# Last stage of a decoder block: a second bank for the expert product, a later wait for the bias row, and another order of two additions

## The chip, the cores and the metric

The kernel runs on one core of a Trainium2 chip. The metric is the device time of one execution in microseconds (us). Of the kernel before, three timed runs are shown: 1370.61, 1376.01 and 1378.86 us, median 1376.01. One more execution was taken with the hardware profiler, and all rows below come from it.

## The reference, cut to what matters

The block has three layers on x of shape (4, 1024, 512), each behind a layer norm: a gated convolution with an MLP, a cross attention to 64 keys per batch, and a mixture of experts with one shared weight matrix. Only the last stage of the kernel is touched; it computes the attention and the experts.

```python
x = x + attn(layernorm(x))                  # stages before
x = x + xattn(layernorm(x), ctx, mask)      # last stage
x = x + ffn(layernorm(x), Wg, We, be)       # last stage

# ffn: every token goes to its best of E=8 experts, cap = 4096/8 tokens each
probs = softmax(h @ Wg); best = argmax(probs); gate = probs[best]
locations = cumsum(one_hot(best)) - 1       # place of the token at its expert
kept = locations < cap
out = gate * kept * (h @ We + be)           # be is one row of 512
```

So the expert part of a token is `gate*kept` times the sum of a product with We and the row be. The kernel adds the two terms to x separately: `gate*kept*(h@We)` from PSUM and `gate*kept*be` made on GpSimd.

## The kernel before

Each engine has its own instruction stream, written out by hand in program order, and engines are tied together by semaphores alone: `wait_ge` ahead of an instruction, `then_inc` behind it. An engine runs its stream strictly in order, so an instruction that waits holds back all that stands behind it on that engine. SyncE (SP) issues all DMAs.

The last stage (`b_sp`, `b_pe`, `b_act`, `b_pool`, `b_dve`) works on 32 row blocks of 128 tokens by 512 (4 batches of 8). It is a software pipeline: `steps` runs 40 steps, and in step n a row block is in each of these places: the layer norm ahead of attention and bo (l = n-2), its transpose (t = n-3), scores and exponentials (s = n-4), the product with the values and the residual (p = n-6), the transpose for the router and the products with Wg and We (w = n-7), the gated sum and the output (y = n-8). The first 8 steps and the last 8 are written out; the 24 between run in a loop. The rows of the first half batch of l and t come from the stage before, so those two are computed here only from row block 4 on.

Order in a step, on each engine, and the lines of it that matter:

- TensorE: transposes of the attention weights ex of p (L1205), transpose of xn2 of t (L1209), score product of s (L1221), transpose of xn3 of w (L1225), LOC, two small matmuls that count a token's place at its expert, for y (L1229, L1230), value product of p (L1238), router product R of w, 8 columns (L1247), expert product of w, twelve matmuls of 128x512 (L1249). Products are recorded under the helper's lines L67 to L69, transposes under L1188. Ahead of the expert product stands `at_least(pe, y_done, w)` (L1248): it waits until the gated sum of the row block before has read the one bank.
- VectorE: low part of prT for p (L1392), statistics of l (L1380 to L1387), low part of x2T for t (L1392), masked scores sc and their extremum mx for s (L1415, L1419), low part of x3T for w (L1392); for y the reciprocal rden (L1424), kv and kept (L1427), gf (L1432), gk (L1433), the gated product added to the rows, xs (L1438); for p the residual x2 (L1443) and its statistics; for w the router's maximum, eqp, pm and oh (L1449 to L1461); for s ri and rw (L1465, L1469).
- ScalarE: high parts of prT, x2T and x3T (L1273), the normalised rows xn2 of l (L1267), eight exponentials of s (L1292), e8 and its sum den of w (L1300), the normalised rows xn3 of p (L1267).
- GpSimd: mask bias of t (L1326), layer norm factors rs and nb of l (L1316, L1318), bo added to the rows of l (L1338); for y the row be scaled by gf, gbe (L1342), added to the rows (L1347), and seen, the running count (L1349); factors of p; ex times rw of s (L1355).
- SP: the output DMA of y (L1174), and behind it the load of a new row block into the same slot of the ring xr (L1177). At the head of the stage it issues, in this order, Wg, be and We (L1166 to L1168), behind the store and load of the rows x1 that the stage before ends with (L688, L690).

Before its first step GpSimd waits for be, for the mask (`c_mask`, from L1366 on VectorE) and for small constants (L1359 to L1361). All eight banks of PSUM have one use each (L1106): two of them, R_B and LOC_B, hold 8 columns of 512.

Of the kernel before, what the change touches and what calls it, by code (L numbers as in the profile page):

```python
# [62 lines left out]
def product3(pe, out, chunks, start=True, stop=True):  # L63

    last = len(chunks) - 1
    for n, (l_hi, l_lo, r_hi, r_lo) in enumerate(chunks):
        pe.matmul(out, l_hi, r_hi, start=start and n == 0, stop=False)  # L67
        pe.matmul(out, l_hi, r_lo, start=False, stop=False)  # L68
        mm = pe.matmul(out, l_lo, r_hi, start=False, stop=stop and n == last)  # L69
    return mm  # L70


def bass_decoder_kernel(
# [11 lines left out]
    with top:  # L85
# [1017 lines left out]
        e8, den, rden = cb_("e8", [P, E]), cb_("den", [P, 1]), cb_("rden", [P, 1])  # L1103
        kv, kept, gk, gf = cb_("kv", [P, E]), cb_("kept", [P, 1]), cb_("gk", [P, 1]), cb_("gf", [P, 1])

        T2_B, S_B, PT_B, PV_B, T3_B, WE_B, R_B, LOC_B = bank  # L1106
        S_SCALE = 1.0 / (LN_SCALE * W_SCALE)
        PV_SCALE = 1.0 / (PROB_SCALE * W_SCALE)

# [54 lines left out]
        def b_sp(sp):  # L1164
            kn = "(k p) n -> p k n"
            sp.dma_start(wg_raw[:, :, :], Wg.rearrange(kn, p=P)).then_inc(w_landed["wg"], 16)  # L1166
            sp.dma_start(be_row[:, :], be.partition_broadcast(P)).then_inc(w_landed["be"], 16)
            sp.dma_start(we_raw[:, :, :], We.rearrange(kn, p=P)).then_inc(w_landed["we"], 16)  # L1168

            def step(b, k, j):  # L1170
                y = j(Y_AT)
                if real(y):
                    sp.wait_ge(yb_done, y + 1)
                    sp.dma_start(out_v[(b - 1) * BSUBS + k], xr[:, k, :]).then_inc(out_stored[k], 16)  # L1174
                if not isinstance(b, int):
                    sp.wait_ge(out_stored[k], 16 * b)
                    sp.dma_start(xr[:, k, :], x1_dram[b * HALVES + k // SUBS, :, k % SUBS, :])\  # L1177
                      .then_inc(x1_landed[k], 16)


            steps(sp, step, lambda sp: sp.wait_ge(x1_stored, 16 * TILES))
            for n in range(RING):
                sp.wait_ge(out_stored[n], 16 * B)

        def b_pe(pe):
            def transpose4(dst, src, done):
                for c in range(KD):
                    tr = pe.transpose(dst[:, c * P:(c + 1) * P], src[:, c * P:(c + 1) * P], ident[:, :])  # L1188
                tr.then_inc(done, 1)

            def pairs(lhs, rhs, chunks):
                return [(lhs[:, 0, c, :], lhs[:, 1, c, :], rhs[:, 0, c, :], rhs[:, 1, c, :])
                        for c in range(chunks)]

            def batch_of(w, b):
                return w[:, b] if isinstance(b, int) else w[:, bass.ds(b, 1)].rearrange("p b t k n -> p (b t) k n")

            def step(b, k, j):
                p, t, s, w, y = j(PV_AT), j(T2_AT), j(S_AT), j(WE_AT), j(Y_AT)
                if real(p):  # L1200
                    if isinstance(b, int) and p == 0:
                        a_over(pe)
                    pe.wait_ge(pr_done, p + 1)
                    at_least(pe, pt_lo, p)
                    transpose4(PT_B, ex[:, (k - PV_AT) % 4, :, :].rearrange("p h n -> p (h n)"), pt_tr)  # L1205
                if fresh(t):
                    pe.wait_ge(xn2_done, t - AHEAD + 1)
                    at_least(pe, t2_lo, t - AHEAD)
                    transpose4(T2_B, xn2[:, (k - T2_AT) % 2, :], t2_tr)  # L1209
                if real(s):  # L1210
                    sb_ = b if k >= S_AT else b - 1
                    if isinstance(b, int) and s == 0:
                        pe.wait_ge(m_landed[0], 16)
                    if fresh(s):
                        pe.wait_ge(t2_lo, s - AHEAD + 1)
                        rows = x2T[:, (k - S_AT) % 2]
                    else:
                        pe.wait_ge(xt_lo, TILES * SUBS + s + 1)
                        rows = xT[:, :, :, s * P:(s + 1) * P]
                    at_least(pe, sc_done, s)  # L1220
                    product3(pe, S_B[:, :], pairs(rows, batch_of(m_w, sb_), KD)).then_inc(s_done, 1)  # L1221
                if real(w):
                    pe.wait_ge(xn3_done, w + 1)
                    at_least(pe, t3_lo, w)
                    transpose4(T3_B, xn3[:, (k - WE_AT) % 2, :], t3_tr)  # L1225
                if real(y):
                    pe.wait_ge(oh_done, y + 1)
                    pe.wait_ge(seen_done, y + 1)
                    pe.matmul(LOC_B[:, 0:E], tri[:, :], oh[:, (k - Y_AT) % 2, :], start=True, stop=False)  # L1229
                    pe.matmul(LOC_B[:, 0:E], ones_b[:, :], seen[:, :], start=False, stop=True)\  # L1230
                      .then_inc(loc_done, 1)
                if real(p):
                    pb_ = b if k >= PV_AT else b - 1
                    if isinstance(b, int) and p == 0:
                        pe.wait_ge(vw_landed[0], 16)
                    pe.wait_ge(pt_lo, p + 1)
                    at_least(pe, x2_done, p)
                    product3(pe, PV_B[:, :], pairs(prT[:, (k - PV_AT) % 2], batch_of(vw_w, pb_), PAIRS))\  # L1238
                        .then_inc(pv_done, 1)
                if real(w):  # L1240
                    x3 = x3T[:, (k - WE_AT) % 2]
                    if isinstance(b, int) and w == 0:
                        pe.wait_ge(c_lo, 2)
                    pe.wait_ge(t3_lo, w + 1)
                    at_least(pe, eqp_done, w)
                    at_least(pe, den_done, w)
                    product3(pe, R_B[:, 0:E], pairs(x3, wg_w, KD)).then_inc(r_done, 1)  # L1247
                    at_least(pe, y_done, w)  # L1248
                    product3(pe, WE_B[:, :], pairs(x3, we_w, KD)).then_inc(we_done, 1)  # L1249

            def all_loaded(pe):
                pe.wait_ge(m_landed[1], 16 * (B - 1))
                pe.wait_ge(vw_landed[1], 16 * (B - 1))

            steps(pe, step, all_loaded)

        def b_act(act):
# [18 lines left out]
            def step(b, k, j):  # L1276
# [18 lines left out]
                if real(w):  # L1295
                    act.wait_ge(r_done, w + 1)
                    act.wait_ge(nl_done, w + 1)
                    act.wait_ge(eqp_done, w + 1)
                    at_least(act, rden_done, w)
                    act.activation(e8[:, :], R_B[:, 0:E], ACT.Exp, bias=nl[:, :], scale=S_SCALE,  # L1300
                                   accum_out=den[:, :]).then_inc(den_done, 1)
                if real(p):
                    normalise(p, k % 2, xr[:, (k - PV_AT) % RING, :], xn3, rs3, nb3, nb3_done, t3_tr, xn3_done)
# [5 lines left out]
        def b_pool(pool):  # L1309
# [10 lines left out]
            def step(b, k, j):  # L1320
# [11 lines left out]
                if real(l):  # L1332
# [4 lines left out]
                    r = xr[:, (k - LN2_AT) % RING, :]  # L1337
                    pool.tensor_tensor(r, r, bo_row[:, :], ALU.add).then_inc(bo_done, 1)  # L1338
                if real(y):
                    pool.wait_ge(gk_done, y + 1)  # L1340
                    pool.wait_ge(seen_done, y + 1)
                    pool.tensor_tensor(gbe[:, :], be_row[:, :], gf[:, :].to_broadcast([P, D]), ALU.mult)\  # L1342
                        .then_inc(gbe_done, 1)
                    pool.wait_ge(gbe_done, y + 1)
                    pool.wait_ge(y_done, y + 1)
                    r = xr[:, k, :]
                    pool.tensor_tensor(r, r, gbe[:, :], ALU.add).then_inc(yb_done, 1)  # L1347
                    pool.wait_ge(loc_done, y + 1)
# [7 lines left out]
                                       rw[:, (k - S_AT) % 2, :].unsqueeze(2).to_broadcast([P, HEADS, KEYS]),  # L1356
                                       ALU.mult).then_inc(pr_done, 1)

            pool.wait_ge(w_landed["be"], 16)  # L1359
            pool.wait_ge(c_mask, 1)  # L1360
            pool.wait_ge(landed["small"], 16 * SMALL)  # L1361
            steps(pool, step)
# [1 line left out]
        def b_dve(dve):  # L1364
            a_over(dve)
            dve.tensor_scalar(maskb[:, :, :], masku[:, :, :], BIG, -BIG, ALU.mult, ALU.add).then_inc(c_mask, 1)  # L1366
            dve.memset(seen[:, :], 0.0).then_inc(seen_done, 1)

            def split_weights():
                dve.wait_ge(c_hi, 1)  # L1370
# [24 lines left out]
            def step(b, k, j):  # L1395
# [26 lines left out]
                if real(y):  # L1422
# [1 line left out]
                    dve.reciprocal(rden[:, :], den[:, :]).then_inc(rden_done, 1)  # L1424
                    dve.wait_ge(loc_done, y + 1)

                    dve.scalar_tensor_tensor(kv[:, :], LOC_B[:, 0:E], float(CAP), oh[:, (k - Y_AT) % 2, :],  # L1427
                                             ALU.is_le, ALU.mult, accum_out=kept[:, :]).then_inc(kept_done, 1)
                    dve.wait_ge(kept_done, y + 1)
                    dve.wait_ge(rden_done, y + 1)  # L1430
# [3 lines left out]
                       .then_inc(gk_done, 1)  # L1434
                    dve.wait_ge(we_done, y + 1)
                    dve.wait_ge(gk_done, y + 1)  # L1436
                    r = xr[:, k, :]
                    dve.scalar_tensor_tensor(r, WE_B[:, :], gk[:, :], r, ALU.mult, ALU.add).then_inc(y_done, 1)  # L1438
                if real(p):
                    r = xr[:, (k - PV_AT) % RING, :]  # L1440
                    dve.wait_ge(pv_done, p + 1)
# [4 lines left out]
                if real(w):  # L1446

                    dve.wait_ge(r_done, w + 1)
                    dve.tensor_reduce(lm[:, :], R_B[:, 0:E], AX.X, ALU.max).then_inc(lm_done, 1)  # L1449
                    dve.wait_ge(lm_done, w + 1)  # L1450
                    at_least(dve, den_done, w)
                    dve.tensor_scalar(nl[:, :], lm[:, :], -S_SCALE, None, ALU.mult).then_inc(nl_done, 1)
                    dve.scalar_tensor_tensor(eqp[:, :], R_B[:, 0:E], lm[:, :], prio[:, :],
                                             ALU.is_equal, ALU.mult).then_inc(eqp_done, 1)
                    dve.wait_ge(eqp_done, w + 1)
                    dve.tensor_reduce(pm[:, :], eqp[:, :], AX.X, ALU.max).then_inc(pm_done, 1)
# [105 lines left out]
```

## Time and profile before

| | |
|---|---|
| median of the three runs | 1376.01 us |
| profiled execution | 1375.35 us |
| its span, first to last instruction | 1373.5 us |
| busy share of the span: TensorE, VectorE, ScalarE, GpSimd | 96%, 60%, 39%, 36% |
| mean granted clock of TensorE | 0.986 of 2.4 GHz |

The span leaves out a little time around the first and last instruction, so the profiled execution is longer than its span. The busy shares are means over all stages. The last stage starts at about 1022 us and has other shares than the ones before it; the windows and rows that belong to it are shown in the section on rows. Matmuls are pipelined, and their ends in the trace are modelled.

### The profile page before, as it was taken

How to read it: one execution, taken by the hardware profiler on the slowest of the kernel's cores; microseconds unless marked ns; L12 is line 12 of the kernel's file. 1: busy time of each engine (PE TensorE's matmuls, PEld its weight loads, DVE VectorE, ACT ScalarE, POOL GpSimd, SP SyncE). 2: the span in 40 equal slices, each digit the busy share in tenths (PEclk: the TensorE clock that was granted, in tenths of full speed). 3: DMA queues.
4: the chain of work that ended last, by engine and by line, in shares of the span. 5: the costliest groups of instructions: out<-in, count | busy, mean ns of one | idle time of the engine just before them, and what ended most of it. 6: DMA issues, size and time to landing. Idle time of an engine off the chain costs nothing. (4 is left out here: it accounts for less than half of the span.)

```text
span 1373.5 us, 20807 instructions
## 1 busy us (share of the span) xinstructions
PE 1313.7 (96%) x7112; PEld 694.5 (51%) x7112; DVE 823.9 (60%) x2011; ACT 542.1 (39%) x1375; POOL 489.8 (36%) x509
## 2 busy tenths in 40 slices
PE   7889999999999999999999999999985999999996
PEld 5335544554554554455455555555532555555553
DVE  5865742853663584275276347438524888888875
ACT  1554431431432342143143234224314666666652
POOL 1103330440341142034034114204205777777764
PEclk9999999999999999999999999999997999999998
DMA  8870001000100100100000010010511111111111
GB/s 284 260 257 31 1 1 62 1 1 31 32 1 1 62 1 1 63 0 1 33 29 0 1 62 1 0 62 1 235 71 40 40 55 54 53 53 53 50 35 39
DMA packets 33281, 70.73 MB, mean 51 GB/s; under 512 B 4017, under 2 KB 12977, under 8 KB 30257
## 3 DMA queue, kind: packets, MB, share of 16 engines
q1 hardware_dynamic: 33200, 69.65, 14.6%
q8 instruction: 51, 0.84, 0.2%
q14 instruction: 30, 0.24, 0.1%
HBM read 44.48 MB, written 25.17 MB: 51 GB/s over the span
## 5 line engine op out<-in xcount | busy, mean ns | idle before, releaser
L67 PE MATMUL bank<-xT,in_w 128*128 128x512 f16 x512 | 194.0, 379 | 1.7 <-DVE xT L209 1.7
L69 PE MATMUL bank<-xT,in_w 128*128 128x512 f16 x512 | 194.0, 379 | 0.0
L68 PE MATMUL bank<-xT,in_w 128*128 128x512 f16 x512 | 194.0, 379 | 0.0
L1051 POOL TENSOR_TENSOR hsum<-hsum,hh 128x512 f32<-128x512 f32 x56 | 71.3, 1273 | 208.9 <-DVE hh L950 208.9
L1046 POOL TENSOR_TENSOR hsum<-zero,hh 128x512 f32<-128x512 f32 x8 | 10.2, 1272 | 354.4 <-DVE hh L950 354.4
L954 DVE SCALAR_TENSOR_TENSOR hT<-hh,hT 128x512 f16<-128x512 f32 x64 | 77.3, 1208 | 44.5 <-ACT hT L876 44.5
L1292 ACT ACTIVATE ex<-sc,mx 128x64 f32<-128x64 f32 x256 | 85.1, 335 | 34.1 <-DVE mx L1419 33.9
L67 PE MATMUL bank<-hT,conv_fc_w 128*128 128x512 f16 x256 | 97.0, 379 | 0.0
L68 PE MATMUL bank<-hT,conv_fc_w 128*128 128x512 f16 x256 | 97.0, 379 | 0.0
L69 PE MATMUL bank<-hT,conv_fc_w 128*128 128x512 f16 x256 | 97.0, 379 | 0.0
L67 PE MATMUL bank<-out_w,hT 128*128 128x512 f16 x256 | 97.0, 379 | 0.0
L68 PE MATMUL bank<-out_w,hT 128*128 128x512 f16 x256 | 97.0, 379 | 0.0
L69 PE MATMUL bank<-out_w,hT 128*128 128x512 f16 x256 | 97.0, 379 | 0.0
L1054 POOL TENSOR_TENSOR qsum<-qsum,sq 128x512 f32<-128x512 f32 x56 | 96.2, 1718 | 0.0
L876 ACT ACTIVATE hT<-hh 128x512 f16<-128x512 f32 x64 | 40.3, 630 | 138.5 <-DVE hh L950 138.5
L854 ACT ACTIVATE cv<-bank 128x512 f16<-128x512 f32 x64 | 37.3, 582 | 141.9 <-PE bank L69 141.9
L69 PEld LDWEIGHTS bank<-xT,in_w 128*128 128x128 f16 x512 | 50.1, 98 | 60.4
L997 DVE SCALAR_TENSOR_TENSOR xs<-bank,xs 128x512 f32<-128x512 f32 x32 | 22.1, 692 | 97.2 <-PE bank L69 97.2
L67 PEld LDWEIGHTS bank<-xT,in_w 128*128 128x128 f16 x512 | 50.1, 98 | 57.2 <-issue 2.1
L68 PEld LDWEIGHTS bank<-xT,in_w 128*128 128x128 f16 x512 | 50.0, 98 | 55.2
L1338 POOL TENSOR_TENSOR xs<-xs,bo_row 128x512 f32<-128x512 f32 x32 | 40.5, 1265 | 86.5 <-DMA be_row<-in_be_dram 51.9
L67 PE MATMUL bank<-cv,conv_fc_w 128*128 128x257 f16 (+1 forms) x256 | 69.6, 272 | 1.1 <-DVE tails L929 1.1
(232 smaller groups left out, 3214.5 us busy)
## 6 DMA issues: line engine op xcount, KB each, us to landing
xs<-in_x_dram SPq DMA_DIRECT2D x8, 1024.0 KB, 5.2
x_scratch<-xs SPq DMA_DIRECT2D x8, 1024.0 KB, 3.9
out_dram<-xs SPq DMA_DIRECT2D x32, 256.0 KB, 2.0
xs<-x_scratch SPq DMA_DIRECT2D x24, 256.0 KB, 3.1
m_scratch<-raw SPq DMA_DIRECT2D x16, 256.0 KB, 2.7
vw_scratch<-xT SPq DMA_DIRECT2D x16, 256.0 KB, 3.4
in_w<-m_scratch SPq DMA_DIRECT2D x4, 1024.0 KB, 6.9
conv_fc_w<-vw_scratch SPq DMA_DIRECT2D x4, 1024.0 KB, 6.9
```

What stands on the lines that cost most here:

```text
L67: pe.matmul(out, l_hi, r_hi, start=start and n == 0, stop=False)
L68: pe.matmul(out, l_hi, r_lo, start=False, stop=False)
L69: mm = pe.matmul(out, l_lo, r_hi, start=False, stop=stop and n == last)
L854: act.activation(cv[:, g % 2, 0:2, HALO:HALO + HALF], bank[0][:, :].rearrange("p (i q) -> p q i", q=2), ACT.Copy, scale=P_SCALE / (W_SCALE ...
L876: act.activation(hT[:, 0, q, :], hh[:, q % 2, :], ACT.Copy, scale=H_SCALE / (P_SCALE * W_SCALE)).then_inc(h_hi, 1)
L954: dve.scalar_tensor_tensor(hT[:, 1, g, :], hh[:, g % 2, :], H_SCALE / (P_SCALE * W_SCALE), hT[:, 0, g, :], ALU.mult, ALU.subtract).then_in ...
L997: dve.scalar_tensor_tensor(xs[:, half, s, :], bank[OUT_BANK[s]][:, :], 1.0 / (H_SCALE * W_SCALE), xs[:, half, s, :], ALU.mult, ALU.add).th ...
L1046: pool.tensor_tensor(hsum[:, :], zero[:, :], hh[:, 0, :], ALU.add).then_inc(h_sum, 1)
L1051: pool.tensor_tensor(hsum[:, :], hsum[:, :], hh[:, g % 2, :], ALU.add).then_inc(h_sum, 1)
L1054: pool.tensor_tensor(qsum[:, :], qsum[:, :], sq[:, g % 2, :], ALU.add).then_inc(q_sum, 1)
L1292: e = act.activation(ex[:, (k - S_AT) % 4, h, :], sc[:, q, h, :], ACT.Exp, scale=-1.0, bias=mx[:, q, h:h + 1], accum_out=su[:, q, h:h + 1])
L1338: pool.tensor_tensor(r, r, bo_row[:, :], ALU.add).then_inc(bo_done, 1)
```

## The change

Four edits, all in the last stage.

- PSUM: LOC and R share one bank (8 columns each), and the expert product uses the two banks that this leaves, in turn. TensorE's wait ahead of the expert product keeps its text, but `y_done` now starts at 1 (a memset increments it at the head of `b_dve`), so it asks for the gated sum of two row blocks before. As the shared bank must not be written while it is read, TensorE waits for `den_done` ahead of LOC and for `kept_done` ahead of R.
- GpSimd waits for be at its first use, in the step of the first y, and no longer ahead of its first step.
- GpSimd adds gbe to the rows as soon as gbe is there (and xn3, which reads the same rows, is done), and no longer waits for the gated sum. VectorE's gated sum waits for that addition.
- The output DMA waits for the gated sum in place of GpSimd's addition.

```diff
-        T2_B, S_B, PT_B, PV_B, T3_B, WE_B, R_B, LOC_B = bank
+        T2_B, S_B, PT_B, PV_B, T3_B = bank[0:5]
+        WE_BANK = (bank[5], bank[7])
+        R_B, LOC_B = bank[6][:, 0:E], bank[6][:, E:2 * E]
...
# b_sp
-                    sp.wait_ge(yb_done, y + 1)
+                    sp.wait_ge(y_done, y + 2)
...
# b_pe
                     pe.wait_ge(oh_done, y + 1)
+                    pe.wait_ge(den_done, y + 1)
                     pe.wait_ge(seen_done, y + 1)
...
                     at_least(pe, den_done, w)
+                    at_least(pe, kept_done, w)
+                    product3(pe, R_B, pairs(x3, wg_w, KD)).then_inc(r_done, 1)
                     at_least(pe, y_done, w)
-                    product3(pe, WE_B[:, :], pairs(x3, we_w, KD)).then_inc(we_done, 1)
+                    product3(pe, WE_BANK[(k - WE_AT) % 2][:, :], pairs(x3, we_w, KD)).then_inc(we_done, 1)
...
# b_pool
                 if real(y):
+                    if isinstance(b, int) and y == 0:
+                        pool.wait_ge(w_landed["be"], 16)
                     pool.wait_ge(gk_done, y + 1)
...
                     pool.wait_ge(gbe_done, y + 1)
-                    pool.wait_ge(y_done, y + 1)
+                    pool.wait_ge(xn3_done, y + 1)
                     r = xr[:, k, :]
                     pool.tensor_tensor(r, r, gbe[:, :], ALU.add).then_inc(yb_done, 1)
...
-            pool.wait_ge(w_landed["be"], 16)
             pool.wait_ge(c_mask, 1)
...
# b_dve
             dve.memset(seen[:, :], 0.0).then_inc(seen_done, 1)
+            dve.memset(pad_dve[:, :], 0.0).then_inc(y_done, 1)
...
                     dve.wait_ge(we_done, y + 1)
                     dve.wait_ge(gk_done, y + 1)
+                    dve.wait_ge(yb_done, y + 1)
                     r = xr[:, k, :]
-                    dve.scalar_tensor_tensor(r, WE_B[:, :], gk[:, :], r, ALU.mult, ALU.add).then_inc(y_done, 1)
+                    dve.scalar_tensor_tensor(r, WE_BANK[(k - Y_AT) % 2][:, :], gk[:, :], r, ALU.mult, ALU.add).then_inc(y_done, 1)
```

## Rows read from the trace of the kernel before

**Rows 1.** The page, its first line: the span.

```profile
span 1373.5 us, 20807 instructions
```

**Rows 2.** Windows: stretch, length, busy us (instructions) of PE, PEld, DVE, ACT, POOL, clock, DMA.

```profile
1074.00:1330.00 256.00, 248.54 (x1602) 137.52 (x1600) 210.94 (x749) 158.15 (x596) 190.31 (x257) 1.00 0.17 52
1042.00:1058.00 16.00, 10.30 (x52) 5.13 (x52) 9.12 (x21) 10.77 (x40) 10.43 (x12) 0.99 0.01 2
```

**Rows 3.** Waits, 1074 to 1330: who <- for whom, us in total, times, longest.

```profile
ACT x3T L1273 <- PE bank L1188: 54.9, 26, 2.2
DVE prT L1392 <- ACT prT L1273: 27.7, 26, 1.3
...
PEld bank L67 <- DVE xs L1438: 9.8, 26, 0.7
...
ACT xn L1267 <- POOL nb L1318: 3.6, 13, 0.3
```

**Rows 4.** Timeline, VectorE, x2 of row blocks 0, 25, 29: start, length, instruction.

```profile
1074.22 0.68 DVE L1443 SCALAR_TENSOR_TENSOR xs<-bank,xs 128x512 f32<-128x512 f32 x1
...
1321.05 0.68 DVE L1443 SCALAR_TENSOR_TENSOR xs<-bank,xs 128x512 f32<-128x512 f32 x1
...
1355.45 0.69 DVE L1443 SCALAR_TENSOR_TENSOR xs<-bank,xs 128x512 f32<-128x512 f32 x1 [0.62 <-PE bank L69]
```

**Rows 5.** Timeline, one step of the loop, VectorE and GpSimd.

```profile
1197.10 0.69 DVE L1392 SCALAR_TENSOR_TENSOR prT<-bank,prT 128x512 f16<-128x512 f32 x1 [0.93 <-ACT prT L1273]
...
1198.78 0.68 DVE L1392 SCALAR_TENSOR_TENSOR x2T<-bank,x2T 128x512 f16<-128x512 f32 x1
...
1201.17 1.27 POOL L1338 TENSOR_TENSOR xs<-xs,bo_row 128x512 f32<-128x512 f32 x1 [1.42 <-ACT xn L1267]
...
1201.30 0.15 DVE L1424 RECIPROCAL rden<-den 128x1 f32<-128x1 f32 x1
...
1202.01 0.75 DVE L1438 SCALAR_TENSOR_TENSOR xs<-bank,gk,xs 128x512 f32<-128x512 f32 x1
...
1202.40 1.04 POOL L1342 TENSOR_TENSOR gbe<-be_row,gf 128x512 f32<-128x512 f32 x1
...
1202.67 0.68 DVE L1443 SCALAR_TENSOR_TENSOR xs<-bank,xs 128x512 f32<-128x512 f32 x1
```

**Rows 6.** Timeline near the end, in brackets idle time before and its releaser.

```profile
1345.65 0.15 DVE L1424 RECIPROCAL rden<-den 128x1 f32<-128x1 f32 x1
...
1346.32 1.04 POOL L1342 TENSOR_TENSOR gbe<-be_row,gf 128x512 f32<-128x512 f32 x1 [2.06 <-DVE gk L1433]
...
1347.44 1.27 POOL L1347 TENSOR_TENSOR xs<-xs,gbe 128x512 f32<-128x512 f32 x1
...
1347.72 0.69 DVE L1443 SCALAR_TENSOR_TENSOR xs<-bank,xs 128x512 f32<-128x512 f32 x1 [0.62 <-PE bank L69]
...
1351.90 0.69 DVE L1392 SCALAR_TENSOR_TENSOR prT<-bank,prT 128x512 f16<-128x512 f32 x1 [1.43 <-ACT prT L1273]
...
1353.38 0.15 DVE L1424 RECIPROCAL rden<-den 128x1 f32<-128x1 f32 x1
```

**Rows 7.** Timeline, the head of the stage; last line: DMA issues, us to landing.

```profile
1023.26 0.06 DVE L1367 MEMSET seen<- 128x4 uint32 x1
...
1025.96 0.34 SPq L690 DMA_DIRECT2D xs<-x_scratch  x1
...
1034.32 1.26 POOL L1338 TENSOR_TENSOR xs<-xs,bo_row 128x512 f32<-128x512 f32 x1 [51.88 <-DMA be_row<-in_be_dram]
1035.53 1.26 POOL L1326 TENSOR_TENSOR bias<-hbias,maskb 128x512 f32<-128x512 f32 x1
...
1036.90 0.69 DVE L1415 SCALAR_TENSOR_TENSOR sc<-bank,bias 128x512 f32<-128x512 f32 x1 [13.57 <-POOL bias L1326]
...
xs<-x_scratch SPq DMA_DIRECT2D x2, 1024.0 KB, 4.9
```

**Rows 8.** Timeline, VectorE, rden of row block 30.

```profile
1361.08 0.15 DVE L1424 RECIPROCAL rden<-den 128x1 f32<-128x1 f32 x1
```

More of the change, by code:

```diff
@@ L1227, in step @@
                     pe.wait_ge(oh_done, y + 1)
+                    pe.wait_ge(den_done, y + 1)
                     pe.wait_ge(seen_done, y + 1)
-                    pe.matmul(LOC_B[:, 0:E], tri[:, :], oh[:, (k - Y_AT) % 2, :], start=True, stop=False)
-                    pe.matmul(LOC_B[:, 0:E], ones_b[:, :], seen[:, :], start=False, stop=True)\
+                    pe.matmul(LOC_B, tri[:, :], oh[:, (k - Y_AT) % 2, :], start=True, stop=False)
+                    pe.matmul(LOC_B, ones_b[:, :], seen[:, :], start=False, stop=True)\
                       .then_inc(loc_done, 1)
@@ L1246, in step @@
                     at_least(pe, den_done, w)
-                    product3(pe, R_B[:, 0:E], pairs(x3, wg_w, KD)).then_inc(r_done, 1)
+                    at_least(pe, kept_done, w)
+                    product3(pe, R_B, pairs(x3, wg_w, KD)).then_inc(r_done, 1)
                     at_least(pe, y_done, w)
-                    product3(pe, WE_B[:, :], pairs(x3, we_w, KD)).then_inc(we_done, 1)
+                    product3(pe, WE_BANK[(k - WE_AT) % 2][:, :], pairs(x3, we_w, KD)).then_inc(we_done, 1)
             def all_loaded(pe):
@@ L1299, in step @@
                     at_least(act, rden_done, w)
-                    act.activation(e8[:, :], R_B[:, 0:E], ACT.Exp, bias=nl[:, :], scale=S_SCALE,
+                    act.activation(e8[:, :], R_B, ACT.Exp, bias=nl[:, :], scale=S_SCALE,
                                    accum_out=den[:, :]).then_inc(den_done, 1)
@@ L1425, in step @@
                     dve.wait_ge(loc_done, y + 1)
-                    dve.scalar_tensor_tensor(kv[:, :], LOC_B[:, 0:E], float(CAP), oh[:, (k - Y_AT) % 2, :],
+                    dve.scalar_tensor_tensor(kv[:, :], LOC_B, float(CAP), oh[:, (k - Y_AT) % 2, :],
                                              ALU.is_le, ALU.mult, accum_out=kept[:, :]).then_inc(kept_done, 1)
@@ L1448, in step @@
                     dve.wait_ge(r_done, w + 1)
-                    dve.tensor_reduce(lm[:, :], R_B[:, 0:E], AX.X, ALU.max).then_inc(lm_done, 1)
+                    dve.tensor_reduce(lm[:, :], R_B, AX.X, ALU.max).then_inc(lm_done, 1)
                     dve.wait_ge(lm_done, w + 1)
@@ L1452, in step @@
                     dve.tensor_scalar(nl[:, :], lm[:, :], -S_SCALE, None, ALU.mult).then_inc(nl_done, 1)
-                    dve.scalar_tensor_tensor(eqp[:, :], R_B[:, 0:E], lm[:, :], prio[:, :],
+                    dve.scalar_tensor_tensor(eqp[:, :], R_B, lm[:, :], prio[:, :],
                                              ALU.is_equal, ALU.mult).then_inc(eqp_done, 1)
```

## Prediction

> **What bounds the kernel now.** I began with the page. The span is 1373.5 us [rows 1] and the profiled execution took 1375.35 us, so 1.85 us lie around the span; that execution is 0.66 us under the median of the three runs shown (1376.01), and all sums below are made against it. The change touches only the last stage, so the next view was the table of windows over that stage. From 1074 to 1330 us TensorE is busy 248.54 of 256 us at a granted clock of 1.00, that is 2.4 GHz, and VectorE 210.94 [rows 2]. Read alone, that row says that TensorE is the bound. But a busy TensorE is a modelled number, so I looked at who waits for whom in the same stretch. There TensorE does wait for the row that holds the expert bank (L1438), 26 times for 9.8 us; yet VectorE also waits for ScalarE's first part of prT 26 times, 27.7 us or 1.07 us a step [rows 3]. So both engines sit in loops of nearly one length, and the loop through VectorE has to be added up.
>
> Call the gated product's instruction (L1438) xs, the attention residual (L1443) x2, the low part of prT (L1392) prT, and the reciprocal that opens the gate's arithmetic (L1424) rden. One turn of the loop is four pieces.
> - prT to rden, VectorE without a pause: 1197.10 to 1201.30, 4.20 us [rows 5].
> - rden to xs: 1201.30 to 1202.01, 0.71 us [rows 5].
> - xs to x2: 0.66 us [rows 5].
> - x2 to the next prT: statistics on VectorE, factors on GpSimd, xn and prT on ScalarE in program order, then VectorE again: 1347.72 to 1351.90, 4.18 us in a step where GpSimd held nothing up [rows 6].
>
> The sum is 9.75 us. The trace has x2 at 1074.22 for the first row block with a y part and at 1321.05 for the 26th, 25 steps later: 9.87 us a step [rows 4]. The 0.12 us over the sum is ScalarE's wait for GpSimd's nb, 3.6 us in 13 of 26 steps, 0.14 us a step [rows 3]. So the loop through VectorE, GpSimd and ScalarE sets the step, and TensorE runs just beside it. Anything put into this loop is paid in full.
>
> **The wait for row be.** The GpSimd queue is held at the head of the stage until be has landed: its first instruction starts at 1034.32 after an idle time of 51.88 us that the landing ended; VectorE's sc waits 13.57 us for the bias sum behind it [rows 7]. The change leaves the mask as the condition, which is ready when VectorE reaches the memset at 1023.26 [rows 7]; with some 0.1 us for the handover GpSimd starts at 1023.35, 11.0 us earlier, and everything behind moves with it. What could be late next is the second half of x1, which VectorE reads four steps on. It is issued at 1025.96 and takes 4.9 us [rows 7], so it is there at about 1031. The first reader stands behind sc, which moves from 1036.90 to about 1025.9, and behind two turns of exponentials; I expect it near 1036. The wait at the first use costs nothing, as be landed at 1034.3 and the first y part comes after 1060. I take -11.0 us; the ends are -11.4 and 0, if another landing takes the place.
>
> **Two banks for the expert product.** They take away TensorE's wait for xs: 9.8 us over 26 steps, 0.38 us a step at the most [rows 3]. As TensorE does not set the step, I count 0 (ends -0.14 us a step, the part of the step above its even length, and 0). LOC and R now share a bank, which adds two waits on TensorE: LOC for the exponential e of the row block before, which ran a step earlier, and R for kept, which is about 0.3 us behind rden. R needs x3T's low part anyway, and that ends as rden begins. Behind R stand the expert product, two transposes, the S product and the transpose of xn3. In the longer step below TensorE has over 2 us of pauses, so these 0.3 us hide there; without that cover they would be 0.3 us a step. The memset and the output's new condition have no one in the loop behind them. The output DMA and the load into the same ring slot go later by one gated product, with more than a whole step before the load is read.
>
> **The sum ahead of the gated product.** Before, xs followed the gate gk directly and GpSimd's two operations ran beside it and behind it. Now VectorE has to wait in its queue until GpSimd has made gbe and added it. GpSimd can't begin earlier, since gbe still needs gk. Where GpSimd stood waiting for gk, gbe started at 1346.32, 0.67 us behind rden at 1345.65; the add followed at 1347.44, 1.12 us later [rows 6]. From the start of a GpSimd sum of this size to the start of the VectorE instruction that waits for it: 1035.53 to 1036.90, 1.37 us [rows 7]. So rden to xs becomes 0.67 + 1.12 + 1.37 = 3.16 us instead of 0.71: +2.45 us. Queued behind xs on VectorE are x2, the statistics of p, the router's maximum, oh and rw; GpSimd's factors, ScalarE's e and xn, and by ScalarE's order the next prT wait for those. It is all the loop, so nothing hides it.
>
> GpSimd must also be free when gk comes. Now its bo sum starts at 1201.17 and gbe only at 1202.40, 1.10 us behind rden [rows 5], so bo would hold gbe for 0.43 us. But bo waits for ScalarE's xn, which is behind x3T, and x3T waits for TensorE's transposes 26 times, 54.9 us [rows 3]; in a longer step TensorE gets there sooner relative to prT. I take 0 for it, with 0.43 us a step as the upper end. Below, the nb wait of 0.12 us goes, as GpSimd is done with the row before the factors come; that is in the sum already, since 9.75 is without it.
>
> New step: 9.75 + 2.45 = 12.20 us. TensorE needs about 9.56 us of it (248.54 over 26), so it stops being near the bound.
>
> **The sum.** First x2 with a y part: 1074.22 - 11.0 + 2.45 = 1065.67. Then 25 steps of 12.20: 1370.67, where the trace has 1321.05 [rows 4]. Then four steps in which parts fall away. Each has 4.18 + 3.16 + 0.66 = 8.00 us, plus prT to rden: 4.20 without the statistics of the next row (1.68 from prT to x2T [rows 5], less about 0.61 for prT itself) is 3.13; without x2T 2.52; without scores too 1.48, read at 1351.90 to 1353.38 [rows 6], twice. Together 40.61 us, where the trace has 34.40 to x2 at 1355.45 [rows 4]; x2 then stands at 1411.28. From there the trace has 18.05 us to its end. In them rden of the last but one row block comes at 1361.08 [rows 8] as before, its longer wait lies beside TensorE's last expert product, which no longer waits for xs (about -0.7), and the last xs follows GpSimd's add instead of running beside it (about +0.7). I take 0, ends -1 and +3. End of span 1429.3, and with 1.85 around it 1431.2 us: 55.8 us, 4.1%, slower.
>
> **Rivals.**
> 1. Faster: TensorE is the bound, as its busy share says, and VectorE's slack takes in the new wait. Place: VectorE's idle time ahead of prT. It decides if that idle is 2.45 us a step or more. Then the step is at its even length, some 0.14 us shorter, and be's 11.0 us stay: 1375.35 - 11.0 - 3.6 = about 1361. For it: the 97% of TensorE. Against it: the idle is 1.07 us a step [rows 3], and it is itself part of the loop.
> 2. Half hidden: the wait eats the idle ahead of prT. VectorE then has 9.87 - 1.07 + 2.45 = 11.25 us a step, 1.38 more: 25 x 1.38 = 34.5, with the tail some 3, -11.0: about 1402. Against it: prT's first part stands behind xn on ScalarE, and xn behind the x2 that is late.
> 3. The gain at the head is swallowed by another landing: 1431 + 11 = 1442.
> 4. The clock. The new step leaves TensorE several short pauses. In 1042 to 1058 it was busy only 10.30 of 16 us and was still granted 0.99 [rows 2], so the row speaks for full clock. If it fell to 1.2 GHz throughout, 9.56 us of work would become some 19 us a step: 25 x 7 more, about 1600. The Trainium skill (TensorE: Matmul & The Clock Gate, "A second HAM failure mode: psum-queue depth-cycling") tells of a kernel whose many short idles between groups of matmuls made the clock go back and forth; that rule would bring this rival about, and the row of 0.99 does not bear it out here.
>
> **How the numbers follow.** Forecast 0.72, rival 1 0.05, rival 2 0.11, rival 3 0.09, rival 4 0.03. The likeliest case alone spans 1424 (a bank gain, a bit less stall) to 1442 (bo's 0.43 us a step). The range reaches down to rival 2 and up past rival 3: 1404 to 1445. What a measurement of this kernel can tell from no change is about 0.5%, 7 us. Faster has 0.03 and no change 0.02 (rival 1 with and without the head's gain), slower 0.95.
>
> **What would show it.** GpSimd's first bo near 1023.4 and sc near 1025.9 show the head. A wait of VectorE at L1438's successor for GpSimd's add, once in each of 32 row blocks and near 2.4 us, shows the stall; x2 every 12.2 us shows that it is paid in full. No wait of the expert product for xs shows the banks. TensorE's busy share should fall to about 9.5 of 12.2 with the clock still near 1.00. The prediction is wrong if x2 keeps its 9.9 us or if VectorE's wait ahead of prT shrinks to nothing.

## The result, and the profile after

The changed kernel takes 1431.24 us (median of four runs, 1429.12 to 1433.29) against 1377.43 us before: a ratio of 1.0398, 95% interval 1.0356 to 1.0440. It is 4% slower; the forecast's sum came to 1431.2. The profiled execution took 1429.12 us, its span is 1427.1 us. In this execution the stages ahead of the change were done 3.05 us sooner than in the one before (VectorE's memset of seen stands at 1020.21 instead of 1023.26 [rows 7]), so absolute times differ by that much, and lengths are what is compared.

The head of the stage, timeline of the changed kernel (start, length, engine, line, instruction; in brackets idle time before it and what ended it):

```profile
1020.21 0.06 DVE L1372 MEMSET seen<- 128x4 uint32 x1
...
1020.40 1.26 POOL L1342 TENSOR_TENSOR xs<-xs,bo_row 128x512 f32<-128x512 f32 x1 [41.02 <-DVE maskb L1371]
1021.62 1.26 POOL L1330 TENSOR_TENSOR bias<-hbias,maskb 128x512 f32<-128x512 f32 x1
...
1022.99 0.69 DVE L1421 SCALAR_TENSOR_TENSOR sc<-bank,bias 128x512 f32<-128x512 f32 x1 [2.70 <-POOL bias L1330]
...
1062.18 0.68 DVE L1450 SCALAR_TENSOR_TENSOR xs<-bank,xs 128x512 f32<-128x512 f32 x1
...
1367.94 0.68 DVE L1450 SCALAR_TENSOR_TENSOR xs<-bank,xs 128x512 f32<-128x512 f32 x1
...
1393.31 1.12 PE L1190 MATMUL bank<-ident,xn 128*128 128x128 f32 x4 [3.24 <-ACT xn L1271]
...
1409.08 0.68 DVE L1450 SCALAR_TENSOR_TENSOR xs<-bank,xs 128x512 f32<-128x512 f32 x1
```

GpSimd now starts 0.19 us behind the memset, where it stood 11.06 us behind it [rows 7]: the mask releases it, no longer be. The rows of L1450 are x2 in the steps whose y part is row block 0, 25 and 29 (x2 itself then belongs to the row block two further on), and answer to [rows 4]: 305.76 us for 25 steps, 12.23 us a step instead of 9.87.

One step of the loop in the changed kernel, VectorE and GpSimd; it answers to [rows 5] and [rows 6]:

```profile
1200.87 0.69 DVE L1398 SCALAR_TENSOR_TENSOR prT<-bank,prT 128x512 f16<-128x512 f32 x1 [0.93 <-ACT prT L1277]
...
1204.46 1.27 POOL L1342 TENSOR_TENSOR xs<-xs,bo_row 128x512 f32<-128x512 f32 x1 [0.93 <-ACT xn L1271]
...
1205.07 0.15 DVE L1430 RECIPROCAL rden<-den 128x1 f32<-128x1 f32 x1
...
1205.74 1.04 POOL L1348 TENSOR_TENSOR gbe<-be_row,gf 128x512 f32<-128x512 f32 x1
...
1206.86 1.27 POOL L1353 TENSOR_TENSOR xs<-xs,gbe 128x512 f32<-128x512 f32 x1
...
1208.27 0.75 DVE L1445 SCALAR_TENSOR_TENSOR xs<-bank,gk,xs 128x512 f32<-128x512 f32 x1 [2.61 <-POOL xs L1353]
1208.94 0.68 DVE L1450 SCALAR_TENSOR_TENSOR xs<-bank,xs 128x512 f32<-128x512 f32 x1
...
1213.09 0.69 DVE L1398 SCALAR_TENSOR_TENSOR prT<-bank,prT 128x512 f16<-128x512 f32 x1 [0.93 <-ACT prT L1277]
```

Read the column of starts: from rden to xs 3.20 us instead of 0.71, with an idle time of 2.61 us that GpSimd's addition ends; the rest of the turn is as it was, prT to rden 4.20 us, xs to x2 0.67, x2 to prT 4.15. bo ends just as gbe can start, so it does not hold gbe up.

Who waits for whom in the changed kernel, 1060 to 1385 us (us in total, times, longest):

```profile
ACT e L1304 <- DVE eqp L1460: 109.6, 27, 4.3
...
DVE xs L1445 <- POOL xs L1353: 70.9, 27, 2.8
...
PE bank L67 <- DVE kv L1433: 26.2, 25, 1.1
DVE prT L1398 <- ACT prT L1277: 25.4, 27, 1.0
```

The row that the new order brings is the second one, 2.63 us a time. The third is TensorE's pause ahead of the router product R, 1.05 us a time, which the new wait for kept ends. The last row is the slack that one might have hoped would take it in: 0.94 us a step, hardly less than the 1.07 of [rows 3]. TensorE's wait for xs is gone from the list. A window of the steady part (length, busy us of PE, PEld, DVE, ACT and POOL, granted clock, DMA):

```profile
1100.00:1300.00 200.00, 162.40 (x1010) 84.33 (x1009) 133.59 (x478) 101.86 (x374) 122.54 (x164) 1.00 0.14 45
```

Every engine has become idler: TensorE 81% instead of 97% [rows 2], VectorE 67%. The granted clock of this stretch is 1.00. In the tail it is lower for a while: TensorE stands still for 3.24 us ahead of the transposes of xn3 at 1393.31 (shown above), and the window behind that pause reads

```profile
1394.00:1396.00 2.00, 1.94 (x9) 0.90 (x8) 1.34 (x6) 0.60 (x1) 0.00 (x0) 0.50 0.03 8
```

A granted clock of 0.50 is the lower of TensorE's two levels, 1.2 GHz.

### The profile page after: what moved, and what is told of

It reads as the page before. It is cut to its first block and busy times, and to the rows that moved or that the text cites. A ratio compares the mean times of both kernels' runs of the same rounds, so it can differ in the third digit from the quotient of the medians.

```text
span 1427.1 us, 20839 instructions
## 1 busy us (share of the span) xinstructions
PE 1323.1 (93%) x7112; PEld 691.2 (48%) x7112; DVE 822.4 (58%) x2012; ACT 544.0 (38%) x1375; POOL 492.2 (34%) x509
## 5 line engine op out<-in xcount | busy, mean ns | idle before, releaser
L1445 DVE SCALAR_TENSOR_TENSOR xs<-bank,gk,xs 128x512 f32<-128x512 f32 x32 | 24.0, 751 | 83.9 <-POOL xs L1353 83.9
```

What stands on the lines that cost most here:

```text
L1445: dve.scalar_tensor_tensor(r, WE_BANK[(k - Y_AT) % 2][:, :], gk[:, :], r, ALU.mult, ALU.add).then_inc(y_done, 1)
```

## The experiments

Nine kernels: four that split the change into its parts, two that test what sets the step, and three that go on from there. Each was timed against the kernel before on the same chip; the medians of that kernel range from 1375.32 to 1377.43 us, so differences between kernels timed in different rounds are good to some 2 us.

### The late wait for be alone

```diff
 # before, b_pool
                 if real(y):
+                    if isinstance(b, int) and y == 0:
+                        pool.wait_ge(w_landed["be"], 16)
...
-            pool.wait_ge(w_landed["be"], 16)
```

> The kernel before with the wait for row be alone moved to its first use. If the head of the stage is held by that landing and by nothing close behind it, GpSimd starts some 11 us earlier and the time falls to about 1366 us; the step of the loop stays at 9.87 us. Rival: another landing (the second half of x1, the expert weights) takes its place, and the time stays at about 1377.

1366.13 us against 1375.32, ratio 0.9940 (0.9920 to 0.9961): 9.2 us faster. No other landing takes the place.

### The second bank alone

```diff
 # before: LOC and R in one bank, the expert product in two
-        T2_B, S_B, PT_B, PV_B, T3_B, WE_B, R_B, LOC_B = bank
+        WE_BANK = (bank[5], bank[7])
+        R_B, LOC_B = bank[6][:, 0:E], bank[6][:, E:2 * E]
 # TensorE: waits for den_done (LOC) and kept_done (R); y_done starts at 1
 # order of the additions and place of be's wait as before:
-                    pool.wait_ge(y_done, y + 1)
+                    pool.wait_ge(y_done, y + 2)
```

> The kernel before with the second bank for the expert product alone (LOC and R in one bank, both new waits of TensorE). If the loop through VectorE, GpSimd and ScalarE sets the step, TensorE loses its wait for xs and the step stays between 9.75 and 9.87 us: 1374 to 1378 us. Rival 1, TensorE is the bound: the step falls by up to 0.38 us, about 1367 us. Rival 2, the new waits cost on TensorE: the step rises by up to 0.3 us, about 1385 us.

1369.22 us against 1375.32, ratio 0.9952 (0.9929 to 0.9975): 6.1 us faster, more than the theory allowed and less than rival 1 asked for. Its timeline shows where it comes from:

```profile
1209.03 1.27 POOL L1342 TENSOR_TENSOR xs<-xs,bo_row 128x512 f32<-128x512 f32 x1 [0.92 <-ACT xn L1271]
...
1209.64 0.15 DVE L1429 RECIPROCAL rden<-den 128x1 f32<-128x1 f32 x1
...
1210.31 1.04 POOL L1346 TENSOR_TENSOR gbe<-be_row,gf 128x512 f32<-128x512 f32 x1
```

In the step of [rows 5] bo began 0.13 us ahead of rden and gbe 1.10 us behind it; here bo begins 0.61 us ahead and gbe 0.67 behind. The steps now have the even length, 9.71 to 9.75 us, apart from four of 9.78 to 9.88; 25 of them take 243.4 us instead of 246.8 [rows 4].

With one bank TensorE is late by its wait for xs, so the transpose of xn3 is late, and with it x3T, xn2, bo, gbe, the factors and the next xn3. In the kernel before, ScalarE's xn3 of the step of [rows 5] shows the end of this chain:

```profile
1205.76 0.81 ACT L1267 ACTIVATE xn<-xs,nb,rs 128x512 f32<-128x512 f32 x1 [0.28 <-POOL nb L1318]
```

That is the long way round to the 0.27 us by which every second step was longer. The links between are read from the program's order and these rows; that the bank is behind them is what the run shows. The other part lies in the tail: the four steps behind the 25 take 33.27 us against 34.40 [rows 4], and it is 16.2 us from there to the end against 18.05. The three parts are 3.4, 1.1 and 1.9 us.

### The new order alone

```diff
 # before
-                    sp.wait_ge(yb_done, y + 1)
+                    sp.wait_ge(y_done, y + 1)
-                    pool.wait_ge(y_done, y + 1)
+                    pool.wait_ge(xn3_done, y + 1)
                     dve.wait_ge(gk_done, y + 1)
+                    dve.wait_ge(yb_done, y + 1)
```

> The kernel before with the order of the two additions alone changed: GpSimd's sum first, VectorE's gated product waits for it, the output waits for the gated product. If the whole loss is that wait in the loop, the step is 12.2 us and the time 1440 to 1444 us, the changed kernel plus the 11 us of the head. Rival: a part of the loss is the waits of the shared bank; then the step is under 12.0 us and the time under 1435.

1512.99 us against 1375.32, ratio 1.0997 (1.0967 to 1.1027): 138 us slower, which neither theory had. Waits from 1080 to 1300 us:

```profile
PE bank L67 <- DVE xs L1439: 49.2, 16, 3.4
PEld bank L67 <- DVE xs L1439: 47.5, 15, 3.5
DVE xs L1439 <- POOL xs L1347: 46.1, 15, 3.4
...
ACT prT L1273 <- PE bank L1188: 25.2, 15, 2.7
```

Two windows of the same kernel (columns as above), the steady part and the stretch behind one pause, and two lines of its timeline:

```profile
1100.00:1300.00 200.00, 156.85 (x850) 80.03 (x849) 113.63 (x397) 84.59 (x317) 101.32 (x136) 0.85 0.11 35
...
1255.00:1258.00 3.00, 3.00 (x8) 1.06 (x7) 2.55 (x13) 0.84 (x3) 0.76 (x3) 0.50 0.23 87
```

```profile
1254.03 0.75 DVE L1439 SCALAR_TENSOR_TENSOR xs<-bank,gk,xs 128x512 f32<-128x512 f32 x1 [3.05 <-POOL xs L1347]
...
1254.84 0.61 PE L67 MATMUL bank<-we_w,x3T 128*128 128x512 f16 x1 [3.05 <-DVE xs L1439]
```

VectorE's wait for GpSimd is there as forecast. But with a single bank the expert product must wait for xs too, 3.05 us in the step shown. Behind it in TensorE's queue stand the transposes of ex and xn2, the score product and the transpose of xn3, and the next prT and x3T need those: ScalarE's prT now waits for TensorE in every step (the last row of the waits, 1.7 us a time). That is a second loop, through TensorE, of 14 to 15.6 us.

The pauses of three microseconds also cost clock: it stands at 0.50 behind the pause and at 0.85 on the mean, and the first eight matmuls of the product start 0.40 to 0.43 us apart (1255.24, 1255.66, 1256.09) where they stand 0.22 apart at 2.4 GHz. The product so ends some 1.7 us later. In every step of the loop from its second on, six or more of the twelve matmuls have this wider spacing. The step shown is 14.31 us, 2.10 more than in the changed kernel: 0.43 because bo holds gbe up, 0.13 from prT to rden, and 1.54 from x2 to prT, where prT waits 1.41 us for the transposes behind the product. By an estimate from these numbers the lower clock alone accounts for that 1.54; no run holds the clock up, so this share is not shown by itself.

The Trainium skill (TensorE: Matmul & The Clock Gate, "A second HAM failure mode: psum-queue depth-cycling") tells of a clock that goes back and forth with pauses between groups of matmuls. This kernel agrees, with 0.50 behind the pause of 3.05 us and 1.00 later in the step (1258.60 to 1265.00); the changed kernel, whose TensorE pauses for at most 1.1 us between matmuls in its steady part, keeps 1.00 there.

### Two banks and the late wait, old order

```diff
 # the changed kernel
-                    sp.wait_ge(y_done, y + 2)
+                    sp.wait_ge(yb_done, y + 1)
-                    pool.wait_ge(xn3_done, y + 1)
+                    pool.wait_ge(y_done, y + 2)
-                    dve.wait_ge(yb_done, y + 1)
```

> The changed kernel with the order of the two additions undone (two banks and the late wait for be stay). Theory: 1363 to 1367 us, step 9.75 to 9.87. Rival, the shared bank's waits are a part of the loss: step above 10 us and 1372 us or more. Rival, TensorE is the bound: about 1356 us.

1360.36 us against 1375.32, ratio 0.9885 (0.9867 to 0.9904): 15.0 us faster, and 9.2 + 6.1 is 15.3, so these two parts add. That is 2.6 us under the range expected, as the second bank was counted at nothing there. Against this kernel the new order costs 70.9 us.

### Half of GpSimd's sum

```diff
 # the changed kernel; the other half of be's term is left out
-  gbe[:, :], be_row[:, :], gf.to_broadcast([P, D])
+  gbe[:, 0:D // 2], be_row[:, 0:D // 2], gf.to_broadcast([P, D // 2])
-  pool.tensor_tensor(r, r, gbe[:, :], ALU.add)
+  pool.tensor_tensor(r[:, 0:D // 2], r[:, 0:D // 2], gbe[:, 0:D // 2], ALU.add)
```

> The changed kernel with gbe and its addition over 256 of the 512 columns (the other half of be's term is left out). If the wait for GpSimd's sum is paid in full in every step, the step falls by just as much as the two operations together get shorter; if half the columns take about half the time plus a fixed part, that is 1.0 to 1.2 us, step 11.0 to 11.2, time 1395 to 1400 us. Rival, only a part of the wait is on the path: the step falls by less than the two operations do, 1410 us or more.

```profile
1215.67 0.15 DVE L1430 RECIPROCAL rden<-den 128x1 f32<-128x1 f32 x1
...
1216.35 0.61 POOL L1348 TENSOR_TENSOR gbe<-be_row,gf 128x256 f32<-128x256 f32 x1
1217.04 0.72 POOL L1353 TENSOR_TENSOR xs<-xs,gbe 128x256 f32<-128x256 f32 x1
...
1217.90 0.75 DVE L1445 SCALAR_TENSOR_TENSOR xs<-bank,gk,xs 128x512 f32<-128x512 f32 x1 [1.64 <-POOL xs L1353]
```

The timeline above gives 2.23 us from rden to xs instead of 3.20, 0.97 less, and the step is 11.23 to 11.25 us, 0.98 less. 1401.57 us, 29.7 us below the changed kernel; 31 blocks at 0.97 are 30. What is taken off the wait comes back whole. The rival of a wait that is half hidden falls. The time lies a little above the range expected, as half the columns save 42% and not half.

### A third less of the expert product

```diff
 # before; the pass with the low part of the rows is left out
-                    product3(pe, WE_B[:, :], pairs(x3, we_w, KD)).then_inc(we_done, 1)
+                    for c in range(KD):
+                        pe.matmul(WE_B[:, :], x3[:, 0, c, :], we_w[:, 0, c, :], start=c == 0, stop=False)
+                        mm = pe.matmul(WE_B[:, :], x3[:, 0, c, :], we_w[:, 1, c, :], start=False, stop=c == KD - 1)
+                    mm.then_inc(we_done, 1)
```

> The kernel before with a third of the expert product left out (four of its twelve matmuls, the pass with the low part of the rows), so that TensorE has 0.86 us less in each step. If the loop through VectorE, GpSimd and ScalarE sets the step, it goes to its even length 9.72 us and no lower: 1367 to 1375 us. Rival, TensorE is the bound: step about 9.0 us, 1352 us or less.

1372.64 us against 1377.03, ratio 0.9969 (0.9950 to 0.9988). x2 of two row blocks that follow each other:

```profile
1203.47 0.68 DVE L1446 SCALAR_TENSOR_TENSOR xs<-bank,xs 128x512 f32<-128x512 f32 x1
...
1213.18 0.68 DVE L1446 SCALAR_TENSOR_TENSOR xs<-bank,xs 128x512 f32<-128x512 f32 x1
```

9.71 us: the even length and no less, though TensorE has 0.86 us less to do; over the 25 steps the mean falls from 9.87 to 9.74 us. TensorE's work did not set the step of the kernel before, at a busy share of 97%. The Trainium skill (Perfetto Trace Analysis, "Identifying the Most-Contended Engine") says that the matmul busy share is no good measure of how close TensorE is to its roofline. What this case shows is a neighbour of that: a share of 97% did not say which engine sets the step, as 0.86 us less work gave 0.13 us.

### The gated product at the end of VectorE's step

```diff
 # the changed kernel, b_dve: the wait for yb_done and xs moved behind rw
                     dve.tensor_scalar(rw[...], ri[:, :], attends[...], None, ALU.mult).then_inc(rw_done, 1)
+                if real(y):
+                    dve.wait_ge(we_done, y + 1)
+                    dve.wait_ge(gk_done, y + 1)
+                    dve.wait_ge(yb_done, y + 1)
+                    dve.scalar_tensor_tensor(r, WE_BANK[...], gk[:, :], r, ALU.mult, ALU.add).then_inc(y_done, 1)
```

> The changed kernel with the gated product and its wait moved behind rw, to the end of VectorE's step; all else as changed. The wait for GpSimd's sum then lies beside x2, the statistics and the router's work, and xs lies in VectorE's idle time ahead of prT, which the second bank allows. The loop is 0.66 us shorter than 9.75, and TensorE's 9.4 to 9.5 us become the bound: 1346 to 1356 us. Rival: GpSimd's sum now delays the factors of p and with them the loop, or GpSimd becomes the bound; then the step is 9.7 us or more and the time 1360 or more.

1357.43 us against 1377.03, ratio 0.9865 (0.9830 to 0.9899). It keeps the new order, with the later output DMA, and is 74 us faster than the changed kernel: the sum now runs beside x2, the statistics and the router. The time is 1.4 us above the range expected, and the step is 9.56 us, between the theory's 9.5 and the rival's 9.7. ScalarE's row in the waits from 1080 to 1300 us points to the reason, which the last experiment tests:

```profile
ACT xn L1271 <- POOL nb L1322: 17.4, 27, 0.8
```

GpSimd's addition and seen now stand ahead of the factors that xn3 needs, so nb is late.

### Two banks and the new order, be's wait at the head

```diff
 # the changed kernel, b_pool: be's wait put back
-                    if isinstance(b, int) and y == 0:
-                        pool.wait_ge(w_landed["be"], 16)
+            pool.wait_ge(w_landed["be"], 16)
```

> The changed kernel with the wait for be put back to the head: two banks and the new order. Against the new order alone (1513 us) it gives the second bank. If one bank made TensorE's expert product wait for xs and so closed a second, longer loop, the banks take that away and the time is that of the changed kernel plus the head's 9 to 11 us: 1438 to 1443 us. Rival, the 1513 us came from something else than the bank: 1480 us or more.

1443.80 us against 1377.03, ratio 1.0494 (1.0454 to 1.0533). That is 0.8 us above the range expected and far under the rival's 1480. The second bank, worth 6 us in the old order, is worth 69 us in the new one (1512.99 less 1443.80, on two chips). So half of the 138 us was the one bank. The other half stays with the banks: 67 us here, the wait in the loop. Late be is worth 12.6 us (1443.80 less 1431.24).

One row of its tail answers to the transposes at 1393.31 in the changed kernel, behind the same pause:

```profile
1410.49 0.66 PE L1190 MATMUL bank<-ident,xn 128*128 128x128 f32 x4 [3.24 <-ACT xn L1271]
```

Here these transposes still ran at a granted clock of 1.00; it fell only behind them.

### The factors ahead of seen

```diff
 # the kernel with the late gated product, b_pool
                     pool.tensor_tensor(r, r, gbe[:, :], ALU.add).then_inc(yb_done, 1)
+                if real(p):
+                    factors(p, ...)
+                if real(y):
                     pool.wait_ge(loc_done, y + 1)
                     pool.tensor_tensor(seen[:, :], seen[:, :], oh[...], ALU.add).then_inc(seen_done, 1)
-                if real(p):
-                    factors(p, ...)
```

> The kernel with the gated product behind rw, and on GpSimd the factors of p moved ahead of seen (behind the addition). There GpSimd's nb came 0.72 us late for xn3 and the step was 9.56 us. If that lateness is what sets the step, it falls by seen's 0.16 us to 9.40, or to where TensorE stops it at 9.45 to 9.5: 1353 to 1356 us. Rival: TensorE is the bound already, the step stays at 9.55 us and the time at 1357.

1350.91 us against 1376.11, ratio 0.9830 (0.9795 to 0.9864): the fastest of all, 1.7% under the kernel before. Its step is 9.43 to 9.44 us without exception. The window of its steady part, and ScalarE's wait for nb from 1080 to 1300 us:

```profile
1100.00:1300.00 200.00, 200.00 (x1317) 111.23 (x1316) 172.85 (x613) 132.29 (x487) 157.00 (x215) 1.00 0.17 54
...
ACT xn L1271 <- POOL nb L1322: 8.6, 23, 0.5
```

TensorE is never idle here by its modelled ends. The busy time hardly tells this kernel from the one with the late gated product, where the same window has 199.74 us; the step does. ScalarE's wait for nb fell from 17.4 to 8.6 us and TensorE's wait for x3T from 10.3 to 2.0, and that gave 0.12 us a step. The time is under the range that was expected, by more than the step alone gives (0.12 x 25 is 3 us of 6.5); the intervals of the two kernels overlap, and the rest is left open.

## Why the prediction was right, and where it was off

**The loop.** That the loop through VectorE, GpSimd and ScalarE sets the step, and not TensorE at 97%, is shown from both sides: 0.86 us less on TensorE gave 0.13 us a step, 0.97 us less in the loop gave 0.98 us.

**The order of the additions.** Forecast 3.16 us from rden to xs and a step of 12.20; measured 3.20 and 12.21 in most steps. The two ends of that estimate were right as well: bo costs nothing, and VectorE's idle time ahead of prT does not take the wait in (0.94 us of it is still there).

**The wait for be.** Forecast 11.0 us; GpSimd starts 10.9 us sooner against the memset, and alone it brought 9.2 us with an interval of 5.4 to 11.

**The banks.** This step failed in its size: the text counts 0 with a lower end of 0.14 us a step, 3.5 us, and alone they gave 6.1 us: 3.4 by the even step, which is that end, and the rest in the tail and behind it, where the text allowed 0.7 us. In the sum it did little harm, as the sum was made from the even length 9.75. But there the text gave the merit to the new order ("as GpSimd is done with the row before the factors come"); the second bank alone does it.

**What the banks cover.** The text asks what the two new waits of TensorE cost without cover, and not what the new order would cost without the banks. That is the larger number: alone the new order costs 138 us, and with the banks 71 (the changed kernel less the one with the old order). The three parts measured alone add up to 9.2 and 6.1 us won and 138 lost, 122 us slower; the whole change is 54 us slower. The forecast was right in the whole because it was made for the three edits together, with TensorE free of xs. The new wait for kept came out as the text says: R starts 0.37 us behind rden (1205.44 in the step shown), within a pause of 1.05 us, and the step stays the sum of the loop's pieces.

**The tail and the end.** Forecast 40.61 us for four steps, measured 41.14. The difference is one step of 9.94 us instead of 9.48. In it TensorE's transposes of xn3 came behind a pause of 3.24 us, at a granted clock of 0.50, and took 1.12 us; in the kernel with be's wait at the head they came behind the same pause at 1.00, took 0.66, and the step was 9.48. So rival 4, the clock, did come about, in the tail and at a price of about half a microsecond; the 25 steps ran at 1.00. From the last x2 to the end 18.02 us, forecast 18.05. The parts behind that zero were larger than the 0.7 us each that the text has: with the banks and the old order it is 16.4.

**The sum.** Forecast for the end of the span 1429.3; the stage began 3.05 us sooner, which leaves 1426.3, and 1427.1 was measured. The 0.8 us are 0.8 from the 25 steps (305.76 instead of 305.0) and 0.5 from the tail, less 0.4 at the head. That the median of 1431.24 lies so close to 1431.2 is in part luck: the four runs range over 4.2 us, and the stage began 3.05 us sooner than the sum took it to.

## What to carry to other kernels

Where engines pass one block round, add the turn up from rows of starts before believing a busy share; what is put between two links of that turn is paid in every step, however idle the engine is that does it. An addition that commutes can still be on the path: what counts is who waits in order behind it, so move the waiting instruction to where its engine idles (here behind rw) and not the helper's work ahead of it. And a second buffer has no price of its own: it was worth 6 us in one order and 69 in the other, where without it TensorE paused for 3.05 us a step and its clock fell behind the pause.

## What the runs showed of the hardware

GpSimd's addition of 128x512 takes 1.27 us whether VectorE works beside it [rows 6] or stands still through all of it (1206.86 in the changed kernel), so an idle VectorE does not make it shorter. Half the columns took 0.72 us and 0.61 us, of 1.27 and 1.04. In the kernel with the new order and one bank TensorE paused for 3.05 us in most steps; its granted clock stood at 0.50 behind the pause shown and at 0.85 on the mean from 1100 to 1300 us. One pause of 3.24 us in the tail of the changed kernel was followed by 0.50 too (1394 to 1396), while its steady part, with pauses of 1.05 us a step, stayed at 1.00.
